# Routed experts: whole down product ahead of the up product, outputs one tile sooner and by halves

## The diff under test

In every tile but the first TensorE now makes the whole down product of the tile in front, then the up product of the tile at hand. VectorE makes the outputs one tile sooner, the first half ahead of the tile's GELU chunks and the second behind its fifth. The last tile's down product is made half by half, with a semaphore for each half, into PSUM sides that alternate. GpSimd's loop gathers rows three tiles ahead of the tile it adds, not four.

```diff
@@ -1795,6 +1795,7 @@
         w1_hi, w1_lo, w2_hi, w2_lo = sem("q_w1_hi"), sem("q_w1_lo"), sem("q_w2_hi"), sem("q_w2_lo")
         up_done, gelu_done, hhi_done, hlo_done = sem("q_up_done"), sem("q_gelu_done"), sem("q_hhi_done"), sem("q_hlo_done")
         down_done, biased_done, ob_done = sem("q_down_done"), sem("q_biased_done"), sem("q_ob_done")
+        end_down = sem("q_end_down")
         block = ctx.enter_context(nc.Block())
         HALF_W = PIECES // 2
 
@@ -1852,25 +1853,25 @@
 
             all_but_four = pool.value_load(counts_i[0:1, 2 * EXPERTS:2 * EXPERTS + 1], min_val=LEAST * EXPERTS - 4,
                                            max_val=TILES - 4)
-            for s in range(2, 5):
+            for s in range(2, 4):
                 rows_of(s)
             pool.wait_ge(v["o_out"], 16 * NG)
             add(0, 0)
             landed(0, 0)
             add(0, 1)
             with pool.Fori(1, all_but_four) as d:
-                rows_of(within(d + 4, TILES + 1))
+                rows_of(within(d + 3, TILES + 1))
                 landed(d - 1, 1)
                 add(d, 0)
                 landed(d, 0)
                 add(d, 1)
             for d in range(4):
+                if d < 2:
+                    rows_of(within(all_but_four + (d + 3), TILES + 1))
                 landed(all_but_four + (d - 1), 1)
                 add(all_but_four + d, 0, d == 3)
                 landed(all_but_four + d, 0)
                 add(all_but_four + d, 1, d == 3)
-                if d == 0:
-                    rows_of(within(all_but_four + 4, TILES + 1))
             landed(all_but_four + 3, 1)
             pool.wait_ge(rows_in, (all_but_four + 5) * SUB * 16)
 
@@ -1941,35 +1942,46 @@
                 nc.vector.tensor_tensor(hlo[:, f, :], hf[f][:], hhi[:, f, :].bitcast(F32), ALU.subtract
                                         ).then_inc(hlo_done, 1)
 
-            def output(s, e, last=False):
-
-                side = dve.snap(s % 2)
-                rows_out = end_biased if last else biased
+            def biased_half(s, e, m, side, index_out, rows_out):
                 done = within(s - 2)
-                if not last:
-                    dve.wait_ge(ob_free, s * SUB + SUB)
-                dve.wait_ge(down_done, s + 1)
+                nc.vector.tensor_copy(index_out[m][:], meta_all[:, at(done), m, 0:1].rearrange("p o c -> p (o c)"))
+                nc.vector.tensor_tensor(rows_out[:, m, :], psB[:, at(side), m, :].rearrange("p o f -> p (o f)"),
+                                        b2_sb[:, e + 1, :], ALU.add).then_inc(biased_done, 1)
+
+            def weighed_half(s, m, rows_out, ob_out):
+                done = within(s - 2)
+                dve.wait_ge(biased_done, s * SUB + m + 1)
+                nc.vector.tensor_scalar(ob_out[m][:], rows_out[:, m, :],
+                                        meta_all[:, at(done), m, 1:2].rearrange("p o c -> p (o c)").bitcast(F32),
+                                        None, ALU.mult).then_inc(ob_done, 1)
+
+            def half_output(s, e, m):
+
+                dve.wait_ge(ob_free, s * SUB + m + 1)
+                if m == 0:
+                    dve.wait_ge(down_done, s + 1)
+                biased_half(s, e, m, dve.snap(s % 2), index, biased)
+                weighed_half(s, m, biased, ob)
+
+            def last_output(s, e):
+
+                sides = [dve.snap((s + m) % 2) for m in range(SUB)]
                 for m in range(SUB):
-                    nc.vector.tensor_copy((end_index if last else index)[m][:], meta_all[:, at(done), m, 0:1].rearrange("p o c -> p (o c)"))
-                    nc.vector.tensor_tensor(rows_out[:, m, :], psB[:, at(side), m, :].rearrange("p o f -> p (o f)"),
-                                            b2_sb[:, e + 1, :], ALU.add).then_inc(biased_done, 1)
-                for m in range(SUB):
-                    dve.wait_ge(biased_done, s * SUB + m + 1)
-                    nc.vector.tensor_scalar((end_ob if last else ob)[m][:], rows_out[:, m, :],
-                                            meta_all[:, at(done), m, 1:2].rearrange("p o c -> p (o c)").bitcast(F32),
-                                            None, ALU.mult).then_inc(ob_done, 1)
-
-            def tile(s, e, done=None, after=None, late=None, turn=4):
-
+                    dve.wait_ge(end_down, m + 1)
+                    biased_half(s, e, m, sides[m], end_index, end_biased)
+                    weighed_half(s, m, end_biased, end_ob)
+
+            def tile(s, e, after=None, apart=None):
+
+                if apart is not None:
+                    half_output(*apart, 0)
                 high(s, 0)
                 for f in range(FC):
                     if f + 1 < FC:
                         high(s, f + 1)
                     low(s, f)
-                    if f == turn and done is not None:
-                        output(*done)
-                    if f == FC - 1 and late is not None:
-                        output(*late)
+                    if f == 4 and apart is not None:
+                        half_output(*apart, 1)
                     if f == 2:
                         split_x(s + 1)
                     if after is not None and f < HALF_W:
@@ -1990,15 +2002,11 @@
                     nc.vector.tensor_tensor(piece(wlo[w], 0, i), piece(raw, 0, i), piece(whi[w], 0, i).bitcast(F32),
                                             ALU.subtract).then_inc(w1_lo, 1)
 
-                tile(first, e, (first, e - 1) if e > 0 else None, split_w2 if e > 0 else None)
-                last = e == EXPERTS - 1
-                tile(within(first + 1), e, (within(first + 1), e - 1) if e > 0 else None,
-                     None if last else split_w1, late=(within(first + 2), e) if last else None,
-                     turn=0 if last else 4)
+                tile(first, e, split_w2 if e > 0 else None, apart=(within(first + 1), e - 1) if e > 0 else None)
+                tile(within(first + 1), e, None if e == EXPERTS - 1 else split_w1, apart=(within(first + 2), e))
                 dve.sem_inc(begun, 1)
-                further(dve, n, first, lambda s, e=e, last=last:
-                        tile(s, e, None if last else (s, e), late=(within(s + 1, TILES), e) if last else None))
-            output(first + n + 1, EXPERTS - 1, True)
+                further(dve, n, first, lambda s, e=e: tile(s, e, apart=(within(s + 1, TILES), e)))
+            last_output(first + n + 1, EXPERTS - 1)
 
         @block.tensor
         def _(pe):
@@ -2033,18 +2041,29 @@
                 if f == FC - 1:
                     ins.then_inc(down_done, 1)
 
-            def tile(s, e, done=None, fresh=False, apart=False):
+            def last_down(s, e):
+
+                h, sides = e % 2, [pe.snap((s + m) % 2) for m in range(SUB)]
+                for m in range(SUB):
+                    pe.wait_ge(ob_done, (s + m) * SUB + SUB)
+                    for f in range(FC):
+                        if m == 0:
+                            pe.wait_ge(hlo_done, s * FC + f + 1 + FC)
+                        for k, (a, w) in enumerate(((hhi, whi[1 - h]), (hhi, wlo[1 - h]), (hlo, whi[1 - h]))):
+                            ins = nc.tensor.matmul(psB[:, at(sides[m]), m, :].rearrange("p o f -> p (o f)"),
+                                                   a[:, f, P * m:P * m + P], w2_part(w, f),
+                                                   start=(f == 0 and k == 0), stop=(f == FC - 1 and k == 2))
+                    ins.then_inc(end_down, 1)
+
+            def tile(s, e, done=None, fresh=False):
 
                 h = e % 2
                 side = pe.snap(s % 2)
                 if done is not None:
                     done_side = pe.snap(done[0] % 2)
-                if apart:
                     for f in range(FC):
-                        down(*done, f, done_side)
+                        down(*done, f, done_side, fresh)
                 for f in range(FC):
-                    if done is not None and not apart:
-                        down(*done, f, done_side, fresh)
                     if f == 0:
                         pe.wait_ge(xlo_done, s + 2)
                     pe.wait_ge(gelu_done, s * FC + f + 1)
@@ -2062,11 +2081,8 @@
                     pe.sem_inc(begun, 1)
                 tile(first, e, (within(first - 1), e - 1) if e > 0 else None)
                 tile(within(first + 1), e, (first, e), e > 0)
-                further(pe, n, first, lambda s, e=e: tile(s, e, (within(s - 1), e), apart=e == EXPERTS - 1))
-            last = within(first + n - 1)
-            side = pe.snap(last % 2)
-            for f in range(FC):
-                down(last, EXPERTS - 1, f, side)
+                further(pe, n, first, lambda s, e=e: tile(s, e, (within(s - 1), e)))
+            last_down(within(first + n - 1), EXPERTS - 1)
 
 
 # ---- launch: one core; numpy only lays the inputs out ----
```

## The computation

```python
shared = gelu(x @ W1s + b1s) @ W2s + b2s
rw = softmax(x @ Wr)
topw, topi = top_k(rw, 2)
topw = topw / sum(topw)
mask = sum(one_hot(topi, 8) * topw[..., None], axis=-2)
h = gelu(einsum('bsd,edf->bsef', x, W1p) + b1p)        # 256 -> 1024
priv = einsum('bsef,efd->bsed', h, W2p) + b2p          # 1024 -> 256
routed = einsum('bsed,bse->bsd', priv, mask)
return shared + routed
```

## The kernel as it stood

| what | value |
|---|---|
| profiled execution: time / span | 1118.48 us / 1116.8 us |
| granted TensorE clock, mean | 0.97 |
| busy share PE / DVE / ACT / POOL | 93% / 69% / 65% / 57% |
| GELU chunk, ACT L1895, x232 | 0.475 us |
| cast to `q_hhi`, DVE L1937, x232 | 0.303 us |
| split of `q_xlo`, DVE L1931, x29 | 0.681 us |
| bias of a half output, DVE L1954, x56 | 0.413 us |
| weighing of a half output, DVE L1958, x56 | 0.344 us |
| turn, 4 transposes (PE L2013), one of them in the chain | 0.85 us |

### Its profile

How to read it: one execution, slowest core, us unless ns; L and a number is a source line. 1 busy time by engine, 2 the same in 40 slices (tenths; PEclk the granted TensorE clock), 3 DMA queues, 4 the chain that set the end, 5 groups by cost and what they waited for, 6 DMA issues and landing times. The chain is left out here.

```text
span 1116.8 us, 31598 instructions
## 1 busy us (share of the span) xinstructions
PE 1033.0 (93%) x8904; PEld 921.4 (83%) x8904; DVE 775.5 (69%) x1951; ACT 729.2 (65%) x2358; POOL 641.9 (57%) x696
## 2 busy tenths in 40 slices
PE   4779999999999999999979999989999999999992
PEld 3557778778788778778768999989999999999992
DVE  5857777887887887887858754446756766666552
ACT  4777997998998989989966555533444544444420
POOL 4777777777777777777710455422445444444542
PEclk9969999999999999999988999989999999999997
DMA  6644444454454544555446333232424443432222
GB/s 203 221 149 140 139 137 145 146 160 143 153 155 141 155 151 144 155 152 152 139 145 232 95 95 95 61 124 71 111 48 119 91 114 77 119 74 56 44 43 24
DMA packets 86657, 137.22 MB, mean 123 GB/s; under 512 B 14894, under 2 KB 65390, under 8 KB 86448
## 3 DMA queue, kind: packets, MB, share of 16 engines
q0 software_dynamic: 31840, 67.39, 24.7%
q1 hardware_dynamic: 50816, 65.44, 17.5%
q10 hardware_dynamic: 3920, 3.41, 0.9%
HBM read 99.48 MB, written 30.95 MB: 117 GB/s over the span
## 5 line engine op out<-in xcount | busy, mean ns | idle before, releaser
L745 POOL DMA_INDIRECT x_wlo<-h_tab,src_sb x392 | 381.4, 973 | 120.4 <-issue 105.5
L776 ACT ACTIVATE hots<-hot,sh_all 128x64 f32<-128x64 f32 x1568 | 383.9, 336 | 1.4 <-DVE hot L895 1.4
L1102 PE MATMUL psY<-prod,hots 128*64 128x128 f32 x2352 | 281.5, 277 | 0.0
L1102 PEld LDWEIGHTS psY<-prod,hots 128*64 128x64 f32 x2352 | 258.0, 138 | 0.0
L1895 ACT ACTIVATE q_hf<-q_psA,x_b 128x256 f32<-128x256 f32 x232 | 110.2, 475 | 193.9 <-PE q_psA L1382 187.6
L1098 PE MATMUL psY<-prod,hots 128*64 128x256 f32 x784 | 222.1, 404 | 0.0
L1839 POOL DMA_INDIRECT out_rows<-q_ob,q_index x56 | 90.2, 1611 | 151.7 <-DMA out_rows<-q_ob,q_index 84.1
L1937 DVE CAST q_hhi<-q_hf 128x256 fp32r<-128x256 f32 x232 | 70.2, 303 | 115.2 <-ACT q_hf L1895 114.3
L1382 PE MATMUL q_psA<-q_xhi,x_whi 128*128 x464 | 132.0, 284 | 4.9 <-issue 4.9
L2029 PE MATMUL q_psB<-x_whi,q_hhi 128*128 128x256 f32 x464 | 134.7, 290 | 0.6 <-DVE q_ob L1958 0.3
L908 DVE TENSOR_TENSOR prod<-psW,x_wlo 128x768 f32<-128x768 f32 x98 | 93.8, 957 | 54.5 <-PE psW L1086 30.7
(11 more groups left out here) (249 smaller groups left out, 2215.4 us busy)
## 6 DMA issues: line engine op xcount, KB each, us to landing
x_raw<-in_w SPq DMA_DIRECT2D x18, 1024.0 KB, 5.7
x_wlo<-h_tab,src_sb POOLq DMA_INDIRECT x392
u_y<-y_sb SPq DMA_DIRECT2D x11, 512.0 KB
x_sb<-in_x SPq DMA_DIRECT2D x5, 640.0 KB, 5.9
h_tab<-x_raw ACTq DMA_DIRECT2D x5, 640.0 KB, 3.4
base_d<-s_sb SPq DMA_DIRECT2D x5, 640.0 KB, 3.7
cols_hi<-xT_d SPq DMA_DIRECT2D x5, 640.0 KB, 4.5
cols_lo<-xT_d SPq DMA_DIRECT2D x5, 640.0 KB, 5.4
```

Source lines behind the costliest of these rows:

```text
L745: pool.indirect_dma_start(out=rows[t % RING][:, c, :, :].rearrange("p a u -> p (a u)"), out_offset=None, in_=h_tab, in_offset=bass.Indirec ...
L776: ins = nc.scalar.activation(hots[p][:, c, n, :], hot[p][:, c, :], ACT.Copy, scale=sh_all[:, at(j), c, n:n + 1].rearrange("p o n -> p (o n)"))
L1102: ins = nc.tensor.matmul(side[:, k::3 - k, :][:, 0:2, :], hots[p][:, c, k + 1, :], prod[p][:, c, 4::k + 1, :][:, 0:2, :], start=(c == 0 an ...
```

## Timing with the edit

Faster: a run takes 1.6% less time than it did.

The kernel after the change takes 1100.0 us (median of 4 runs, 1099.1 to 1101.89), the kernel before 1119.05 us (4 runs, 1117.12 to 1121.92): a ratio of 0.9836, 95% interval 0.9813 to 0.9859. That is faster, as forecast, by 19.05 us where 11.5 were forecast.

The account below looks back on a forecast made before the run. TensorE was taken to bound the routed part. From 1117.5 us, 9.5 for the tail and 7 for waits on rows came off and 5 of new TensorE waits were added: 1106 us, between 1098 and 1116 us.

Parts of the forecast that it names:

- That TensorE bounds the part and its matmuls stay: Routed part: TensorE sets its time, 29 tiles fill the stage nearly without a gap, and the change leaves the matmuls alone.
- The prediction's 12.3 us: Routed part, one tile on TensorE: sixteen sixes of matmuls at 0.71 to 0.72 us and a 0.85 us transpose turn.
- That 7 us of waiting for rows go, since the gather follows the turn: TensorE ahead of the turns: GpSimd gathers right after each turn, so most of 7 us of waiting goes.
- That low parts would cost 0.3 us in each of 14 tiles, 4 us, and 1 us at the end: Down products: TensorE waits 0.3 us in each weight-splitting tile, 4 us, plus 1 us for the last tile's halves.
- the sum: Whole kernel: 1117.5 us less 9.5 for the tail, less 7 for rows, plus 5 of new waits, 1106 us.
- That the tail shrinks by 9 to 10 us because VectorE makes the outputs sooner: End of the kernel: outputs one tile sooner and by halves cut 21.5 us after TensorE to about 12 us.
- one to two adds: End of the kernel: the adds that, with the closing, remain after TensorE's end, about 12 us.
- The time within the range: Whole kernel: 1106 us forecast, between 1098 and 1116 us.
- The strongest way to the other side: 14 weight-splitting tiles: ScalarE-VectorE hand-overs cost TensorE 2 us each, 28 us, giving 1129 us; slower had chance 0.10.

## Afterwards

### Why the prediction was right, and where it was not

**The main cause.** The change brings a tile's rows in early enough, and it makes the outputs soon enough for that. In the kernel before, GpSimd made both adds of a tile, the second behind the landing of the first, and only then gathered rows; the second gather stood 5.8 us ahead of the turn that needs them (878.35 and 884.11 us). From issue to landing it took 2.8 us in the median, but 4.2 to 6.2 us at seven turns, where a 1 MB DMA load of weights was under way, and there TensorE waited; with one late turn near the end its waits came to 8.5 us. After the change the outputs are made one tile sooner, so the adds find them ready and the gather goes out right behind the turn: 8.7 us ahead of the next one (873.94 and 882.61 us) and 3.0 us ahead of the nearest load. Of the 8.5 us 0.1 are left. TensorE's stretch from the first up product to the last down product fell from 359.04 to 348.50 us and the tail behind it from 19.6 to 13.5 us, together 16.5 of the 18.5 us between the profiled executions; 2.0 us came from an earlier start of the stage, in code that the change leaves alone.

No part does this alone. With the gather ahead of the second add in the kernel before, the waits for rows went (0.2 us left), but 49 us of others came, since the second add and with it the next outputs were late: 1162.05 us against 1121.76. TensorE's new order put alone into the kernel before took 1201.41 us, with 66.5 us of waits for outputs, which free the PSUM side (one of two output areas, used in turn) that a down product writes. Turning one chunk later in the kernel before gave a ratio of 0.9975 with the stretch unchanged: waits for rows 4.6 us less, waits ahead of down products 6.1 us more. And the kernel after with its first half output put back behind the fifth chunk took 1120.11 us against 1119.9, all of the gain gone to low parts that came late.

**That TensorE bounds the part and its matmuls stay: right.** A regular tile takes 11.6 to 12.1 us after the change. The prediction's 12.3 us counted 0.85 us for a turn; that was the first one, at the lower clock, and later ones take 0.44 us.

**That 7 us of waiting for rows go, since the gather follows the turn: right, and somewhat under.** The trace has 8.5 us by the starts of matmuls and 0.1 us after. The step did not say why the rows were late at some turns only, the 1 MB loads beside the gathers. It also missed what followed the longest wait: behind 2.49 us of idle time ahead of a turn at 1085.31 us the granted clock was 0.50 for some 2 us, which cost 1.4 us. And an earlier gather takes away the rows' wait but does not win time by itself, as the 1162.05 us with the gather moved alone show.

**That low parts would cost 0.3 us in each of 14 tiles, 4 us, and 1 us at the end: right in place and size.** The 14 tiles that also split weights lose 0.3 to 0.5 us each inside the down product, 4.8 us by the starts of matmuls, ahead of the chunk whose low part VectorE makes behind the second half output; the last tile loses 0.4 us. The kernel before has no such wait: the 2.6 us inside its down products are mostly single steps of 0.1 us behind a tile's first down matmul.

**What the sum left out.** The stretch gained 10.5 us where 2 were in the sum (7 less 5). Beside the 1.4 us more for rows, 2.0 us of short waits at a tile's first down product went, 1.3 us of the small steps inside down products, and 3.9 us of the rest, lower clock mostly.

**That the tail shrinks by 9 to 10 us because VectorE makes the outputs sooner: the direction right, the size and the mechanism wrong.** It shrank by 6.0 us. TensorE's end was read from its busy time in the last window as 1095.3 us (1040 plus 54.71 is 1094.7) and was 1097.2 us, as TensorE had stood idle for 2.49 us there; so the tail before was 19.6 us, not 21.5 us. And it was not the place of VectorE's line that held the adds: moved ahead by three chunks in the kernel before, it gave 1119.74 us in the one run there is, no gain, and VectorE waited 5.46 us at that line for an add to land. So the buffers hold the outputs. GpSimd's adds before (timeline, idle before and its releaser)

```profile
1084.53 1.62 POOL L1839 DMA_INDIRECT out_rows<-q_ob,q_index  x1 [0.99 <-DVE q_ob L1958]
1089.40 1.58 POOL L1839 DMA_INDIRECT out_rows<-q_ob,q_index  x1 [3.26 <-DMA out_rows<-q_ob,q_index]
1095.34 1.55 POOL L1839 DMA_INDIRECT out_rows<-q_ob,q_index  x1 [4.36 <-DVE q_ob L1958]
1100.05 1.55 POOL L1839 DMA_INDIRECT out_rows<-q_ob,q_index  x1 [3.16 <-DMA out_rows<-q_ob,q_index]
```

come 4.7 to 4.9 us apart within a tile and 5.9 us apart from one tile to the next, since both halves are written only when the second add has landed (the last tile has buffers of its own). After the change

```profile
1071.83 1.59 POOL L1840 DMA_INDIRECT out_rows<-q_ob,q_index  x1 [3.28 <-DMA out_rows<-q_ob,q_index]
1076.66 1.71 POOL L1840 DMA_INDIRECT out_rows<-q_ob,q_index  x1 [3.24 <-DMA out_rows<-q_ob,q_index]
1081.45 1.55 POOL L1840 DMA_INDIRECT out_rows<-q_ob,q_index  x1 [3.08 <-DMA out_rows<-q_ob,q_index]
1086.15 1.55 POOL L1840 DMA_INDIRECT out_rows<-q_end_ob,q_end_index  x1 [3.15 <-DVE q_end_ob L1954]
```

they come 4.7 to 4.9 us apart across the tiles too; in both kernels the very last add comes 6.0 us behind the one before it. When TensorE ended, three adds were still to be issued before the change, the next 2.8 us later, and two after it, the next 1.5 us later. One add of 4.7 us less and 1.4 us less of waiting are the 6.0 us. The prediction's "one to two adds" behind TensorE were two, and 13.5 us, not 12.

**The time within the range** owes something to errors of opposite sign: the tail gained 3.5 us less than the 9.5 in the sum, the stretch 8.5 us more than the 2, and 2.0 us came from an earlier start that nobody forecast.

**The strongest way to the other side** was 2 us of TensorE wait in each of the 14 tiles. It did not happen, but it was near: with the first half output moved behind the fifth chunk those tiles waited 1.2 to 1.6 us each, and the kernel was no faster than before.

What stays open: that the 1 MB loads slow the gathers is read from where the slow ones lie; no run moved the loads alone. What a second buffer for the rows would have given to the old layout was not tried either, so the 8.5 us have not been taken out of it without a new wait in their place. No run has the outputs sooner and the gather where it was, and none frees the buffers by halves alone. The part of the last tile's halves, some 2 us in a trace, lies inside the intervals of the times.

### What to carry to other kernels

When a busy engine shows a few microseconds of waits for one producer, look which of its rounds wait and what else was under way there: here 21 of 29 turns waited for nothing, and seven of the other eight had a 1 MB load beside the gather. Then ask what an earlier place for the producer pushes back. Here it was an add, and behind it the outputs and a PSUM side; the gather moved alone cost 40 us, and with the outputs a tile sooner and by halves 19 us were gained. Before an order is changed, look at who frees the buffer that the moved work writes; here that order alone cost 80 us. On an engine with hardly any room in one stretch of the tile, where a piece of under a microsecond stands can decide: here between a gain of 19 us and none.

### What was not expected of the hardware

After 3.60 us without work TensorE's matmuls came 0.21 us apart instead of 0.118 us in the kernel before with TensorE's new order alone, and the granted clock of the 3 us that followed was 0.51, the 1.2 GHz of the two levels; behind a wait of 1.9 us in the same run it was 1.00. Three windows of that run, columns as above:

```profile
861.00:864.00 3.00, 3.00 (x15) 3.00 (x16) 1.10 (x4) 0.00 (x0) 2.32 (x1) 0.51 0.83 284
...
845.30:848.00 2.70, 2.70 (x23) 2.70 (x24) 1.12 (x4) 0.00 (x0) 2.32 (x1) 1.00 0.02 5
...
942.40:945.00 2.60, 2.60 (x15) 2.60 (x14) 0.00 (x0) 0.00 (x0) 1.21 (x1) 0.51 0.34 33
```

All 13 waits of 3.7 to 3.8 us (by the starts of matmuls) were followed by such a stretch, at first at once, in later tiles only after up to a dozen matmuls at the full clock. Of the 11 waits of 1.9 to 2.1 us one was: the third window, 1.5 us behind a wait that ended at 940.91 us. So a long wait there was paid twice: some 22 us of the stretch lie in wider spacing inside down products, 1.5 to 1.7 us in each of 14 tiles. The Trainium skill, page "TensorE: Matmul & The Clock Gate", section "Part 1: The HAM clock gate", says that the chip sets this clock by how busy TensorE was recently; the first two windows agree, and the third shows that the length of the last wait alone does not decide.
